# Fewer VectorE operations in the routing, one payload row for both experts, and reordered engine lists, in a transformer block with a mixture of experts

**Profiler page.** The page is one execution under the profiler, slowest core; times in us unless marked ns, Lnnn a source line. Parts: engine busy times, 40 slices in busy tenths (PEclk is TensorE's granted clock), DMA queues, the critical chain, the costliest instruction groups (busy, mean ns, idle before and its releaser), DMA issues.

```text
span 786.4 us, 31364 instructions
## 1 busy us (share of the span) xinstructions
PE 578.5 (74%) x11012; PEld 454.3 (58%) x11012; DVE 573.9 (73%) x2262; ACT 486.2 (62%) x979; POOL 432.9 (55%) x486
## 2 busy tenths in 40 slices
PE   3466998999898999988976219999999999720000
PEld 1335776776676777766855117777777777510000
DVE  4456788878878777887766507787777777619997
ACT  4457687777777676877854109888888888600000
POOL 5240677776766777677676732666666666630000
PEclk9769999999999999999996559999999999965555
DMA  6993232232232232335630256667776676219998
GB/s 164 173 325 137 63 105 85 78 104 85 77 99 79 82 101 63 99 102 166 131 96 22 88 177 240 240 234 243 234 242 242 230 238 228 101 49 324 335 332 262
DMA packets 147277, 127.33 MB, mean 162 GB/s; under 512 B 37538, under 2 KB 125699, under 8 KB 147232
## 3 DMA queue, kind: packets, MB, share of 16 engines
q1 hardware_dynamic: 118048, 102.58, 43.0%
q0 software_dynamic: 12288, 15.77, 6.3%
q10 hardware_dynamic: 16896, 8.39, 3.6%
HBM read 73.86 MB, written 62.78 MB: 174 GB/s over the span
## 4 chain that ended last, share of the span: by engine, by line
PE 42%; DVE 20%; issue 16%; POOL 7%; DMA 4%; DVEq 3%; ACT 3%; SPq 2%; POOLq 1%; ACTq 0%
PE ps L541 6%; POOL expert_rows L1168 6%; PE ps L588 6%; PE ps L666 3%; PE ps L667 3%; PE ps L668 3%; DVE z L1094 3%; PE ps L678 3%; PE ps L610 3%; DVE stats L880 3%; PE ps L679 3%; PE ps L680 3%; PE ps L629 3%; DVE z L1099 2%; DVE sc_m L927 2%
## 5 line engine op out<-in xcount | busy, mean ns | idle before, releaser
L1168 POOL DMA_INDIRECT expert_rows<-pay,rows_of x256 | 252.6, 987 | 127.5 <-issue 81.0
L1185 POOL DMA_INDIRECT expert_results<-z,words x128 | 136.8, 1069 | 105.4 <-DVE z L1061 74.0
L709 ACT ACTIVATE z<-xres,shift,rstd 128x128 f32 (+1 forms) x256 | 105.1, 483 | 41.3 <-DVE shift L918 41.3
L1075 DVE TENSOR_TENSOR hlo<-h,hhi 128x512 fp32r<-128x512 f32 x128 | 89.9, 702 | 45.8 <-ACT hhi L819 44.7
L817 ACT ACTIVATE h<-ps,w1x 128x512 f32<-128x512 f32 x128 | 88.3, 690 | 35.0 <-PE ps L668 30.6
L819 ACT ACTIVATE hhi<-ps,w1x 128x512 fp32r<-128x512 f32 x128 | 87.3, 682 | 0.0
L588 PEld LDWEIGHTS ps<-pT,v_sb 32*32 32x32 f32 x4096 | 48.9, 103 | 62.3 <-issue 60.8
L588 PE MATMUL ps<-pT,v_sb 32*32 32x32 f32 x4096 | 59.1, 200 | 29.9 <-DVE sc_m L927 19.9
L566 PE MATMUL ps<-kT,qT 32*32 32x32 f32 x4096 | 57.5, 202 | 7.2 <-issue 2.9
L678 PE MATMUL ps<-hhi,w2x 128*128 128x512 f32 x128 | 56.7, 443 | 4.2 <-issue 4.2
L880 DVE BATCH_NORM_STATS2 stats<-xres 128x6 f32 (+1 forms) x256 | 52.7, 278 | 7.5 <-DMA xres<-in_r_x 3.7
(11 more groups left out here) (149 smaller groups left out, 1342.5 us busy)
## 6 DMA issues: line engine op xcount, KB each, us to landing
w1x<-split_weights SPq DMA_DIRECT2D x33, 514.0 KB, 3.8
w2x<-split_weights SPq DMA_DIRECT2D x33, 512.5 KB
expert_results<-zeros SPq DMA_DIRECT2D x32, 512.0 KB
pay<-expert_rows SPq DMA_DIRECT2D x33, 264.0 KB, 3.6
xres<-in_r_x SPq DMA_DIRECT2D x32, 256.0 KB
hhi<-expert_results SPq DMA_DIRECT2D x16, 512.0 KB, 5.4
hlo<-expert_results SPq DMA_DIRECT2D x16, 512.0 KB, 5.5
out<-z ACTq DMA_DIRECT2D x32, 256.0 KB, 5.8
```

The lines of the kernel that those rows point to most:

```text
L709: m = nc.scalar.activation(z[:, j:j + 1], tile(xres, n, j), ACT.Identity, bias=shift[:, which, j:j + 1], scale=rstd[:, which, j:j + 1])
L1075: ev.tensor_tensor(hlo[:, c], h32[:, c % 2], hhi[:, c].bitcast(F32), ALU.subtract).then_inc(s_h_lo, 1)
L1168: g.indirect_dma_start(rows, bass.IndirectOffsetOnAxis(ap=rows_of[:, odd, k * J + j:k * J + j + 1], axis=0), pay[:, odd, k, j, :], None, b ...
L1185: g.indirect_dma_start(results, bass.IndirectOffsetOnAxis(ap=words[:, slot, j:j + 1], axis=0), yrow[slot][:, j, :], None, bounds_check=K * ...
```

**Starting point.**

| | before |
|---|---|
| time, median of 3 runs | 788.96 us (787.72 to 791.02) |
| profiled execution: its own time | 788.12 us |
| span of the profile | 786.4 us |
| busy PE, share of the span | 578.5 us, 74% |
| busy DVE (VectorE) | 573.9 us, 73% |
| busy ACT (ScalarE) | 486.2 us, 62% |
| busy POOL (GpSimd) | 432.9 us, 55% |
| 60 to 360 us of the span: PE, DVE, ACT, POOL busy | 270.2, 238.3, 228.7, 200.7 us |
| 690 to 786 us: PE, DVE, ACT, POOL busy | 2.4, 72.6, 0, 7.8 us |

**Computes.**

```python
h = layer_norm(x, ln1_w, ln1_b)
q, k, v = (einsum('btc,hcs->bhts', h, W) for W in (Wq, Wk, Wv))
wei = softmax(where(causal, einsum('bhts,bhus->bhtu', q, k) * C ** -0.5, -1e30))
x = x + einsum('bhtu,bhus->bhts', wei, v).transpose(0, 2, 1, 3).reshape(B, T, C) @ Wo + bo
nx = layer_norm(x, ln2_w, ln2_b)
noisy = nx @ Wr + br + noise * softplus(nx @ Wn + bn)
_, idx = top_k(noisy, 2)
router_out = softmax(where(in_top_2, noisy, -1e30))
non_skip = sigmoid(nx @ Wsk + bsk)[..., 0] <= 0.5
expert_out = sum over e of router_out[..., e:e+1] * (relu(nx @ W1[e] + b1[e]) @ W2[e] + b2[e])
final = where(non_skip[..., None], x + expert_out, x)
```

**Modification.**

- Norm: the epsilon is added in ScalarE's logarithm and in the Newton step, half the square of the first root is made by ScalarE, and the Newton operations that are left (newt_b, rstd, shift) are moved behind the score subtraction. The sign that this turns is taken back in the norm scales.
- Routing: the skip test is a sign on ScalarE; skipped tokens get expert number 8, so the one-hot column for them is the last, not the first. The fill of each expert is added to the ranks by a matmul with a row of ones. The gates' difference is taken once, at the end.
- Payload: one row for both experts, with the token's number and both expert numbers as floats. GpSimd no longer makes token numbers; the expert stage works out the row of the result from the block's expert.
- Lists: on TensorE the K product goes ahead of Q, and the z2 transposes ahead of the rank. On ScalarE the payload copy comes early in the next step, the z1 rows late, and the z2 rows before the copy of Q. Behind hT and the root its list was z1 rows, copy of Q, exponential, copy of K, z2 rows, oT, nT, copy of V, payload; it is now copy of K, exponential, z2 rows, copy of Q, oT, nT, z1 rows, copy of V, and a copy of the two top values.

```diff
@@ TensorE, step
-                    nc.tensor.matmul(ps[:, 4, :], wq[:].rearrange("c h s -> c (h s)"), hT[:],
-                                     start=True, stop=True).then_inc(s_q_made, 1)
                     wait(pe, s_nT_made, n - 3)
                     nc.tensor.matmul(ps[:, 6, :], wk[:].rearrange("c h s -> c (h s)"), hT[:],
                                      start=True, stop=True).then_inc(s_k_made, 1)
+                    nc.tensor.matmul(ps[:, 4, :], wq[:].rearrange("c h s -> c (h s)"), hT[:],
+                                     start=True, stop=True).then_inc(s_q_made, 1)
...
                     m.then_inc(s_o_made, 1)
+                n = t - 2
+                if live(n):
+                    pe.wait_ge(s_z2, n + 1)
+                    wait(pe, s_k_copied, upto(n + 4))
+                    transposes(ps[:, 6, :], z2[:, par], s_z2T_made)
                 n = t - 3
                 if live(n):
-                    pe.wait_ge(s_route, n * ROUTE + 10)
+                    pe.wait_ge(s_route, n * ROUTE + 8)
                     wait(pe, s_route, n * ROUTE)
+                    nc.tensor.matmul(ps[:, 7, 384:384 + J * E1].rearrange("p (j e) -> p j e", e=E1), ones_row[:],
+                                     fill[0:1].unsqueeze(1).to_broadcast([1, J, E1]), start=True, stop=False)
...
-                n = t - 2
-                if live(n):
-                    pe.wait_ge(s_z2, n + 1)
-                    wait(pe, s_k_copied, upto(n + 4))
-                    transposes(ps[:, 6, :], z2[:, par], s_z2T_made)
@@ ScalarE, step
+                    nc.scalar.activation(skip_sign[:], logit[:, :, 2 * E], ACT.Sign).then_inc(s_skip_sign, 1)
...
+                n = t - 3
+                if live(n):
+                    wait(act, sent[odd], pair(n, odd, SENT))
...
+                    nc.scalar.activation(pay[:, odd, :, 0:C], z2[:, odd], ACT.Copy)
+                    nc.scalar.activation(pay[:, odd, :, C], words_all[:, bass.ds(n * J, J)],
+                                         ACT.Copy).then_inc(s_pay_made, 1)
                 n = t + 1
                 if live(n):
                     act.wait_ge(s_z1T_made, n + 1)
...
+                    nc.scalar.activation(half_sq[:, which], rstd0[:, which], ACT.Square,
+                                         scale=SQRT_HALF).then_inc(s_norm_sq, 1)
...
-                    nc.scalar.activation(pay[:, par, :, :, 0:C], z2[:, par].unsqueeze(1).to_broadcast([P, K, J, C]),
-                                         ACT.Copy).then_inc(s_pay_made, 1)
+                    nc.scalar.activation(tiles(top2, n), top[:, :, 0:K], ACT.Copy).then_inc(s_top_kept, 1)
@@ VectorE, step
-                    ev.tensor_scalar(var_eps[:, which], moments[:, which, :, 1], EPS, None, ALU.add).then_inc(s_norm, 1)
...
-                    ev.tensor_scalar(keep[:, bass.ds(n * J, J)], logit[:, :, 2 * E], 0.0, None,
-                                     ALU.is_le).then_inc(s_route, 1)
...
-                if norms:
-                    dve.wait_ge(s_norm_r0, t + 3)
-                    ev.tensor_tensor(newt_a[:, which], rstd0[:, which], rstd0[:, which], ALU.mult).then_inc(s_norm, 1)
...
                                      ALU.subtract).then_inc(s_s_less, 1)
+                if norms:
+                    dve.wait_ge(s_norm_sq, t + 3)
+                    ev.scalar_tensor_tensor(newt_b[:, which], moments[:, which, :, 1], EPS, half_sq[:, which], ALU.add,
+                                            ALU.mult).then_inc(s_norm, 1)
...
-                    ev.tensor_tensor(gdiff[:, bass.ds(n * J, J)], top[:, :, 1], top[:, :, 0],
-                                     ALU.subtract).then_inc(s_route, 1)
...
+                               (s_skip_sign, n + 1))
+                    wait(dve, sent[odd], pair(n, odd, SENT))
...
+                    experts_of = pay[:, odd, :, C + 1:C + 1 + K]
+                    ev.scalar_tensor_tensor(experts_of, skip_sign[:].unsqueeze(2).to_broadcast([P, J, K]), float(E),
+                                            top_i[:, :, 0:K], ALU.mult, ALU.max).then_inc(s_route, 1)
...
-                    ev.tensor_tensor(rowno[:], ps[:, 7, 384:384 + J * E1].rearrange("p (j e) -> p j e", e=E1),
-                                     fill[:].unsqueeze(1).to_broadcast([P, J, E1]), ALU.add).then_inc(s_route, 1)
@@ GpSimd, step
-                    g.tensor_copy(pay_u[:, odd, :, :, C], token[:]).then_inc(s_word_made, 1)
-                    apart(pool, (s_word_made, n + 1))
-                    g.tensor_scalar(token[:], token[:], float(K * G), None, ALU.add).then_inc(s_token_next, 1)
...
-                                pay[:, odd, k, j, :], None, bounds_check=E * ER - 1,
+                                pay[:, odd, j, :], None, bounds_check=E * ER - 1,
```

More of the change, by code:

```diff
@@ L141, in build @@
         top = sb("top", [P, J, 8])
+        top2 = sb("top2", [P, N // P, K])
+        skip_sign = sb("skip_sign", [P, J])
+        ones_row = sb("ones_row", [1, P])
         top_i = sb("top_i", [P, J, 8], U32)
-        top_f = sb("top_f", [P, K, J])
         hot = sb("hot", [P, K, J, E + 1])
         hot_any = sb("hot_any", [P, J, E + 1], BF16)
-        rowno = sb("rowno", [P, J, E + 1])
         rowhot = sb("rowhot", [P, K, J, E + 1])
         rows_of = sb("rows_of", [P, 2, K * J], U32)
-        token = sb("token", [P, K, J])
-        pay = sb("pay", [P, 2, K, J, RW])
+        words_all = sb("words_all", [P, N // P])
+        pay = sb("pay", [P, 4, J, RW])
         blocks_of = sb("blocks_of", [P, E])
@@ L193, in build @@
         fin = [z1[:, 0], z1[:, 1], z2[:, 0], z2[:, 1]]
-        xg = [pay[:, i // 2, i % 2] for i in range(4)]
+        xg = [pay[:, i] for i in range(4)]
         yrow = [(z1, z2)[i // 2][:, i % 2] for i in range(4)]
@@ L234, in build @@
         s_norm_r0 = sem("norm_r0")
+        s_norm_sq = sem("norm_sq")
+        s_norm_signs = sem("norm_signs")
         s_z1 = sem("z1_made")
@@ L275, in build @@
         s_gate_exp = sem("gate_exp")
+        s_gate_diff = sem("gate_diff")
         s_gate = sem("gate")
@@ L328, in build @@
         Y_BANKS = (4, 7)
-        NORM = 7
-        ROUTE = 14
+        NORM = 5
+        SQRT_HALF = 0.5 ** 0.5
+        ROUTE = 11
         E1 = E + 1
@@ L592, in step @@
                     m.then_inc(s_o_made, 1)
+                n = t - 2
[3 more added lines that the diff above has]
+                    transposes(ps[:, 6, :], z2[:, par], s_z2T_made)
                 n = t - 3
                 if live(n):
-                    pe.wait_ge(s_route, n * ROUTE + 10)
+                    pe.wait_ge(s_route, n * ROUTE + 8)
                     wait(pe, s_route, n * ROUTE)
+                    nc.tensor.matmul(ps[:, 7, 384:384 + J * E1].rearrange("p (j e) -> p j e", e=E1), ones_row[:],
+                                     fill[0:1].unsqueeze(1).to_broadcast([1, J, E1]), start=True, stop=False)
                     for j in range(J):
                         rank = ps[:, 7, 384 + j * E1:384 + (j + 1) * E1]
-                        nc.tensor.matmul(rank, before[:], hot_any[:, j, :], start=True, stop=(j == 0))
+                        nc.tensor.matmul(rank, before[:], hot_any[:, j, :], start=False, stop=False)
                         for i in range(j):
-                            nc.tensor.matmul(rank, ones[:], hot_any[:, i, :], start=False, stop=(i == j - 1))
+                            nc.tensor.matmul(rank, ones[:], hot_any[:, i, :], start=False,
+                                             stop=(i == j - 1 and j == J - 1))
                     for j in range(J):
@@ L634, in step @@
                     pe.wait_ge(s_nT_made, n + 1)
-                    wait(pe, s_route, n * ROUTE - 2)
+                    wait(pe, s_route, n * ROUTE - 1)
                     nc.tensor.matmul(ps[:, 7, 0:J * LW].rearrange("p (j l) -> p j l", j=J), ones[:],
@@ L719, in step @@
                     nc.scalar.activation(nabs[:], logit[:, :, E:2 * E], ACT.Abs).then_inc(s_noise_abs, 1)
+                    wait(act, s_route, (n - 1) * ROUTE + 6)
+                    nc.scalar.activation(skip_sign[:], logit[:, :, 2 * E], ACT.Sign).then_inc(s_skip_sign, 1)
                     act.wait_ge(s_noise_abs, n + 1)
@@ L723, in step @@
                     nc.scalar.activation(nlog[:], nexp[:], ACT.Ln, bias=one[:]).then_inc(s_noise_log, 1)
+                n = t - 3
+                if live(n):
+                    wait(act, sent[odd], pair(n, odd, SENT))
+                    if isinstance(n, int) and n == 0:
+                        act.wait_ge(s_pay_zeroed, 1)
+                    nc.scalar.activation(pay[:, odd, :, 0:C], z2[:, odd], ACT.Copy)
+                    nc.scalar.activation(pay[:, odd, :, C], words_all[:, bass.ds(n * J, J)],
+                                         ACT.Copy).then_inc(s_pay_made, 1)
                 n = t + 1
@@ L733, in step @@
                 if live(t + 2) or live(t - 2):
-                    act.wait_ge(s_norm, (t + 2) * NORM + 3)
```

(115 more changed lines are left out.)

49 lines of the change are left out of this document (15 added, 34 removed).

**Estimate beforehand.** A loop between VectorE and TensorE was taken to set the step: 0.9 us less on VectorE, 0.4 wait and 0.1 fill matmul on TensorE, net 12 us over 31 steps, plus 3 us of GpSimd tail: 789 - 15 = 774 us, range 758 to 790.

**After the run.** New time over old: 1.0127, so slower.

| | before | after |
|---|---|---|
| time, median of 10 runs each | 791.33 us (785.91 to 793.60) | 802.0 us (796.41 to 811.14) |
| ratio to before | | 1.0127, 95% interval 1.0091 to 1.0163 |
| profiled execution: its own time, span | 788.12, 786.4 us | 810.38, 808.6 us |
| busy PE, DVE, ACT, POOL | 578.5, 573.9, 486.2, 432.9 us | 608.7, 555.7, 493.6, 413.5 us |

A forecast was written before the change was run, and what follows sets the result against it.

The forecast's parts named there:

- The cost of the fill matmul: TensorE's half of the loop: the added fill matmul was to cost 0.1 us a step.
- TensorE's clock, put at nothing in the sum: TensorE: the sum from 789 to 774 us had no term for a change of its clock.
- The forecast gain of 0.4 us a step: Routing and attention pipeline: net gain of 0.4 us a step over 31 steps, 12 us.
- one loop, over the residual add and the statistics on VectorE: Subtraction, attention-times-V, rank, V, transposes, Wo, residual add, statistics, routing, maximum, subtraction: said to set the 11.8 us step.
- the 0.9 us that were to leave VectorE's half of the loop: VectorE: keep test (0.12 us) and epsilon add go, Newton operations (0.69 us) move behind the subtraction; about 0.9 us.
- A wait of 0.4 us of the transposes for z2: TensorE, behind attention-times-V: z2 transposes wait 0.4 us for four ScalarE operations (1.93 us) that now start later.
- The way to a slower kernel: Late z2 and z1 rows on ScalarE, payload copy ahead of hT, stall TensorE over 1.3 us a step; slower: chance 0.14.
- GpSimd's shorter tail: GpSimd sheds token work; its tail of four groups behind the pipeline gets about 3 us shorter.
- stayed as they were, as forecast: Experts and combine, after the pipeline: no change in time.

**Why the prediction was wrong.**

Forecast were 774 us, 758 to 790, and faster; measured were 802 us and a ratio of 1.0127.

**The main cause is the one-row fill matmul that the change puts on TensorE, to add the fill of each expert to the ranks.** With it alone taken out, and its add given back to VectorE, the changed kernel takes 762.46 us, 3.9% less than before the change. So moving that add costs 40 us ((1.0127 - 0.9614) x 791), and the rest of the change is a gain of 30 us. 32 of the 40 us belong to the matmul: with it in place and an operation of the same shape on VectorE (an add of zero to the ranks) the ratio is 1.0016. The other 9 us come in when VectorE loses its operation.

**More than half of that cost, by an estimate, is time at TensorE's lower clock.** The table has the steps that begin between 100 and 365 us of each kernel's profiled execution, from one K product to the next. The granted clock has two levels in the traces, full (2.4 GHz) and half (1.2 GHz).

| kernel | at full clock throughout: steps, mean us | touching the lower clock: steps, mean us |
|---|---|---|
| before the change | 17, 11.60 | 5, 13.00 |
| changed | 10, 11.43 | 10, 13.84 |
| changed, fill matmul taken out | 22, 10.88 | 2, 12.92 |
| changed, z2 rows early again | 20, 11.45 | 2, 13.22 |
| changed, both of these | 23, 11.27 | none |
| changed, a matmul of the same shape with constant input in place of the fill matmul | 18, 11.33 | 4, 13.47 |
| changed, that matmul ahead of attention-times-V | 22, 11.34 | 1, 12.35 |
| changed, with the add of zero on VectorE | 17, 11.36 | 5, 13.33 |

At full clock a step of the changed kernel is no longer than one before the change. The kernel is slower because half of its steps touch the lower clock, where it was a quarter. Its profiled execution took 810 us, so its share is on the high side, but the other runs agree, by an estimate: a run's span times its mean granted clock is the time that it would take at full clock, if TensorE set the pace throughout. Over the runs in the ratios this gives about 684 us before the change, as much for the changed kernel, and 667 us without the fill matmul; what is left of the spans is 105 to 108, 116 and 93 us. So by this estimate some 16 of the 40 us are longer steps and some 23 the lower clock, and the 10 us by which the changed kernel is slower than the one before are the clock's. No run here changes the clock alone, so this is a division of the time and not a proof of what made the clock fall.

- *The cost of the fill matmul, forecast at 0.1 us a step.* This step of the sum failed, twice over. No row stood behind the 0.1. Its own time is 0.34 us at full clock: the trace shows it, like the other float32 products, as two matmuls with two weight loads. And its effect is not its own time: 40 us over 31 steps are 1.3 us a step. A matmul of the same shape with constant input, which waits for nothing and feeds nothing, costs 24 us in its place, and 17 us ahead of attention-times-V. So most of the cost does not hang on what the matmul is for, and part of it is the place. At full clock the two places lengthen a step alike, by 0.45 us: the 0.34 and some waits. Without any such matmul TensorE's products follow each other almost without a gap, 10.62 us from one K product to the next; GpSimd's eight transfers, one every 1.28 us, fill 10.2 us of that and stand close behind.
- *TensorE's clock, put at nothing in the sum.* Between 160 and 360 us the granted clock is 0.97 and 0.95 before the change (in two halves), 0.91 and 0.93 in the changed kernel, and 1.00 without the fill matmul. Over whole executions the kernel before shows 0.854 to 0.873, the changed one 0.840 to 0.864, the one without the fill matmul 0.877 to 0.879. The forecast gain of 0.4 us a step was 0.17 us at full clock (11.60 to 11.43), and the lower clock took more than that back.
- *Which loop sets the step.* The forecast followed one loop, over the residual add and the statistics on VectorE. After the change a second one ends last: scores, maximum, subtraction, Newton step, z2 rows, z2 transposes, V, Wo, logits, scores. The forecast had the late z2 rows in it as a wait and did not close the loop. The fill matmul lies on it.
- *The Newton step moved behind the subtraction, the larger part of the 0.9 us that were to leave VectorE's half of the loop.* With the fill matmul out, the move and the late z2 rows that go with it gain 11 us (762.46 against 773.09 us), and a step at full clock is 0.39 us shorter. With the fill matmul they lose about 13 us (1.0127 against 0.9969), and not at full clock, where the steps are alike (11.43 and 11.45 us): ten steps touch the lower clock against two. Sign and size hang on the fill matmul.
- *A wait of 0.4 us of the transposes for z2.* Right: 0.36 and 0.47 us in two steps of the trace.
- *The way to a slower kernel*, ScalarE's late rows stalling TensorE by 1.3 us a step, 800 us in all. The time came out so, the mechanism only in part. With the z2 rows early again the kernel is level with the one before (0.9969), so the late rows have a share; but the stall is 0.4 us, and with the same late rows, the same early payload and only the fill matmul gone, the kernel takes 762.46 us.
- *The rest.* From the last K product to the first product of the experts it is 72.0 us, after 73.5: 1.5 us less, where GpSimd's shorter tail was to give 3. TensorE's work on the experts (221.9 and 222.0 us) and what follows it (94.7 and 94.0 us) stayed as they were, as forecast.

What stays open: the constant matmul explains 24 of the 40 us. The real one, with an operation more on VectorE, stands 8 us above the constant one and 9 us below the changed kernel. At full clock the steps of all three are alike (11.36, 11.33 and 11.43 us), so it is chiefly the lower clock that tells them apart. Why the clock falls more often with the real matmul, and with a shorter list on VectorE, was not isolated.

**What to carry to other kernels.**

Work moved off an engine has to land somewhere: before a small operation goes to another engine, add up that engine's list for one step and compare it with the step. Here VectorE gave up an add of about 0.2 us and TensorE, whose list nearly filled the step, paid 0.34 us and lost 1.3. Compare steps at the same clock first, and count the steps at each level: at full clock the changed kernel looks no slower than the one before, and only the count shows where its time went. When several edits shift a pipeline that is balanced within a few tenths of a microsecond, test them one by one and in pairs: the same edit (the later Newton step and z2 rows) cost 13 us or gained 11 us, depending on another.

**What the runs showed of the hardware.**

A matmul with one row of weights and 36 columns is not small. In the changed kernel's trace each of its two weight loads took 181 to 184 ns at full clock, where those of the full 128x128 float32 weights of V took 187 to 192 ns. The Trainium skill, "TensorE: Matmul & The Clock Gate", section "LDWEIGHTS (loading the stationary operand)", says that a load's time goes by the columns of the weights and not by the rows; the trace agrees, with these two figures.

The maximum waits for the last score matmul, and its delay behind that matmul's recorded end changes. In the changed kernel, first TensorE, then VectorE:

```profile
251.29 1.93 PE L565 MATMUL ps<-kT,qT 32*32 32x32 f32 x128
```

```profile
253.98 0.69 DVE L927 TENSOR_REDUCE smax<-ps 128x16 f32<-128x512 f32 x1 [0.68 <-PE ps L565]
```

The scores end at 253.22 us by the records, and the maximum, with VectorE idle for 0.68 us, starts 0.76 us later. Without the fill matmul, first TensorE's timeline, then the chain:

```profile
207.34 1.99 PE L566 MATMUL ps<-kT,qT 32*32 32x32 f32 x128
```

```profile
209.40 0.70 DVE smax L925
```

Here it starts 0.07 us after the end. The two kernels are not told apart by this: the first has a delay of 0.07 us too (maximum at 139.5 us), the second one of 0.74 us (at 275.9 us), both with VectorE idle. Ends of matmuls are modelled, so the records may hide where TensorE really was; what holds the signal back was not found.
